# Moving the second LayerNorm's statistics into the attention loop, with the oT copy and the x1 store moved to other places in their queues

### What does this kernel compute?

```python
x = x + _layernorm(_L0_attn_ref(_layernorm(x, axis=-1), Wqkv, bqkv, Wo, bo), axis=-1)   # x: (8, 2048, 4096) f32
x = x + _layernorm(_L0_ffn_ref(_layernorm(x, axis=-1), up, down, perm), axis=-1)

# attention: D = 1024
qkv = einsum('bsc,cf->bsf', x, Wqkv) + bqkv ; q, k, v = three parts of 1024
attn = softmax(einsum('bqd,bkd->bqk', q, k) / sqrt(1024))
return einsum('bqd,dc->bqc', einsum('bqk,bkd->bqd', attn, v), Wo) + bo

# feed-forward: 16 heads of 256 columns, hidden size 1024
t = x[:, perm].reshape(rows, 16, 256)
t = einsum('bhm,hmd->bhd', gelu(einsum('bhd,hdm->bhm', t, up)), down)   # exact gelu
return t.reshape(rows, 4096)[:, unperm]
```

### Which lines change?

The per-row sums, mean, variance, rstd and -mean*rstd of LN3 are computed in the attention loop, on the tile x1b right after the residual add, instead of on x1c at the head of each feed-forward chunk; the small tensors (s1_3 to nmr3) become global so that both blocks see them. The Square of LN3 writes its elementwise output into pb2, which is free then. In the attention loop, the transposes of o move from the end of iteration t to the start of iteration t+1 on TensorE, and the copy of ps_at into oT moves from the middle of VectorE's iteration t to the start of its iteration t+1. The store of x1 moves from the SyncE queue to GpSimd's, behind the load of xr; SyncE keeps only the qt loads.

```diff
@@ attention, sync and gpsimd
                         d = sy.dma_start(out=qt[t % 2][:], in_=src)
                         sq[t % 2].inc(d, 16)
-                        if t >= 1:
-                            j = t - 1
-                            sy.wait_ge(s_x1.h, t)
-                            if j >= 2:
-                                sy.wait_ge(s_x1s[j % 2].h, 16 * (j // 2))
-                            d = sy.dma_start(out=x1_hh[j],
-                                             in_=x1b[j % 2][:])
-                            s_x1s[j % 2].inc(d, 16)
...
                         sxr[t % 2].inc(d, 16)
+                        if t >= 1:
+                            j = t - 1
+                            g.wait_ge(s_x1.h, t)
+                            if j >= 2:
+                                g.wait_ge(s_x1s[j % 2].h, 16 * (j // 2))
+                            d = g.dma_start(out=x1_hh[j], in_=x1b[j % 2][:])
+                            s_x1s[j % 2].inc(d, 16)
...
@@ attention, tensor
                     for t in range(T + 1):
+                        if t >= 1:
+                            tn.wait_ge(s_oe.h, t)
+                            tn.wait_ge(s_ae.h, AB * t)
+                            if t >= 2:
+                                tn.wait_ge(s_ote.h, t - 1)
+                            last = None
+                            for dt in range(8):
+                                last = tn.transpose(
+                                    ps_at[:, dt, :],
+                                    o_sb[:, dt * 128:(dt + 1) * 128], identG[:])
+                            s_ot.inc(last)
...
                             s_oa.inc(last1)
-                            tn.wait_ge(s_oe.h, t + 1)
-                            tn.wait_ge(s_ae.h, AB * (t + 1))
-                            last = None
-                            for dt in range(8):
-                                last = tn.transpose(
-                                    ps_at[:, dt, :],
-                                    o_sb[:, dt * 128:(dt + 1) * 128], identG[:])
-                            s_ot.inc(last)
@@ attention, vector
                     for t in range(T + 1):
+                        if t >= 1:
+                            v.wait_ge(s_ot.h, t)
+                            if t >= 3:
+                                v.wait_ge(s_pj.h, 8 * (t - 2))
+                            a = v.tensor_copy(oT[(t - 1) % 2][:], ps_at[:])
+                            s_ote.inc(a)
...
-                        if t < T:
-                            v.wait_ge(s_ot.h, t + 1)
-                            if t >= 2:
-                                v.wait_ge(s_pj.h, 8 * (t - 1))
-                            a = v.tensor_copy(oT[t % 2][:], ps_at[:])
-                            s_ote.inc(a)
...
                             s_x1.inc(a)
+                            v.wait_ge(s_x1.h, t)
+                            a = v.reduce_sum(s1_3[:, t - 1:t],
+                                             x1b[(t - 1) % 2][:], axis=AX.X)
+                            ach_v.rt(v, a)
+                            a = v.tensor_scalar(out=mean3[:, t - 1:t],
+                                                in0=s1_3[:, t - 1:t],
+                                                scalar1=1.0 / C, scalar2=None,
+                                                op0=ALU.mult)
+                            ach_v.rt(v, a)
+                            v.wait_ge(s_q3.h, t)
+                            v.tensor_mul(msq3[:, t - 1:t], mean3[:, t - 1:t],
+                                         mean3[:, t - 1:t])
+                            a = v.tensor_scalar(out=var3[:, t - 1:t],
+                                                in0=s2_3[:, t - 1:t],
+                                                scalar1=1.0 / C, scalar2=EPS,
+                                                op0=ALU.mult, op1=ALU.add)
+                            ach_v.rt(v, a)
+                            a = v.tensor_sub(var3[:, t - 1:t], var3[:, t - 1:t],
+                                             msq3[:, t - 1:t])
+                            s_v3.inc(a)
+                            v.wait_ge(s_r3.h, t)
+                            a = v.scalar_tensor_tensor(
+                                out=nmr3[:, t - 1:t], in0=mean3[:, t - 1:t],
+                                scalar=-1.0, in1=rstd3[:, t - 1:t],
+                                op0=ALU.mult, op1=ALU.mult)
+                            ach_v.rt(v, a)
@@ attention, scalar
                             s_nm.inc(a)
+                            s.wait_ge(s_x1.h, t)
+                            a = s.activation(pb2[(t - 1) % 2][:],
+                                             x1b[(t - 1) % 2][:], AF.Square,
+                                             accum_out=s2_3[:, t - 1:t])
+                            s_q3.inc(a)
+                            s.wait_ge(s_v3.h, t)
+                            a = s.activation(lnv3[:, t - 1:t], var3[:, t - 1:t],
+                                             AF.Ln)
+                            ach_s.rt(s, a)
+                            a = s.activation(rstd3[:, t - 1:t], lnv3[:, t - 1:t],
+                                             AF.Exp, scale=-0.5)
+                            s_r3.inc(a)
@@ feed-forward, scalar (the same sums go from VectorE's part, L743 to L770)
-                        for tl in range(FTS):
-                            tg = c * FTS + tl
-                            s.wait_ge(sxl.h, 16 * (c + 1))
...
-                            a = s.activation(scr3[:], x1c[:, tl, :],
-                                             AF.Square,
-                                             accum_out=s2_3[:, tg:tg + 1])
-                            ssq3.inc(a)
-                        s.wait_ge(sv3.h, FTS * (c + 1))
...
-                        s.wait_ge(sn3.h, c + 1)
+                        s.wait_ge(sxl.h, 16 * (c + 1))
```

More of the change, by code:

```diff
@@ L109, in build_program @@
         s_x1s = [Sem(gctx, nc, f"a_sx1s{i}") for i in range(2)]
+        s_q3 = Sem(gctx, nc, "a_sq3")
+        s_v3 = Sem(gctx, nc, "a_sv3")
+        s_r3 = Sem(gctx, nc, "a_sr3")
         sxl = Sem(gctx, nc, "f_sxl")
@@ L129, in build_program @@
         sost = [Sem(gctx, nc, f"f_sost{i}") for i in range(2)]
+        s1_3 = gctx.enter_context(nc.sbuf_tensor("s1_3", [128, T], F32))
+        s2_3 = gctx.enter_context(nc.sbuf_tensor("s2_3", [128, T], F32))
+        mean3 = gctx.enter_context(nc.sbuf_tensor("mean3", [128, T], F32))
+        var3 = gctx.enter_context(nc.sbuf_tensor("var3", [128, T], F32))
+        msq3 = gctx.enter_context(nc.sbuf_tensor("msq3", [128, T], F32))
+        lnv3 = gctx.enter_context(nc.sbuf_tensor("lnv3", [128, T], F32))
+        rstd3 = gctx.enter_context(nc.sbuf_tensor("rstd3", [128, T], F32))
+        nmr3 = gctx.enter_context(nc.sbuf_tensor("nmr3", [128, T], F32))
         qch_v = Sem(gctx, nc, "qch_v")
@@ L402, in _ @@
                         sxr[t % 2].inc(d, 16)
+                        if t >= 1:
[5 more added lines that the diff above has]
+                            s_x1s[j % 2].inc(d, 16)
+                    j = T - 1
+                    g.wait_ge(s_x1.h, T)
+                    g.wait_ge(s_x1s[j % 2].h, 16 * (j // 2))
+                    d = g.dma_start(out=x1_hh[j], in_=x1b[j % 2][:])
+                    s_x1s[j % 2].inc(d, 16)
+                    for ss in s_x1s:
+                        g.wait_ge(ss.h, ss.n)
                 @blk.tensor
@@ L614, in build_program @@
             s1p4 = E(nc.sbuf_tensor("s1p4", [128, FTS, G], F32))
[L615 to L622, removed]
             s1_4 = E(nc.sbuf_tensor("s1_4", [128, T], F32))
@@ L714, in _ @@
                             tg = c * FTS + tl
-                            s.wait_ge(ssq3.h, FTS * (c + 1))
                             if tg >= 1:
@@ L742, in _ @@
                     for c in range(NF):
[L743 to L771, removed]
                         for tl in range(FTS):
```

### Where does the old version spend its time?

The page is one execution under the profiler, slowest core; times in us unless marked ns, Lnnn a source line. Parts: engine busy times, 40 slices in busy tenths (PEclk is TensorE's granted clock), DMA queues, the critical chain, the costliest instruction groups (busy, mean ns, idle before and its releaser), DMA issues. The chain is left out here.

```text
span 2803.9 us, 25295 instructions; the slowest of 8 cores (2786.9 to 2803.9 us)
## 1 busy us (share of the span) xinstructions
PE 1719.0 (61%) x9433; PEld 906.3 (32%) x9600; DVE 646.3 (23%) x1384; ACT 870.1 (31%) x683; POOL 104.5 (4%) x201
## 2 busy tenths in 40 slices
PE   1225999999999026655656647626913950880692
PEld 1223444444444003222322323204512530550451
DVE  4552000000000002222322222233134124224323
ACT  4453000001100001121121121236555554554555
POOL 0000000000000000000000000000100100110010
PEclk9557999999999558887877878868966975995896
DMA  5441323333231971112112121152761764585282
GB/s 91 75 78 34 66 50 64 54 59 58 56 63 37 176 118 34 34 34 68 34 36 66 34 57 45 34 145 52 139 178 59 136 127 157 91 147 183 45 136 120
DMA packets 83270, 229.23 MB, mean 82 GB/s; under 512 B 38976, under 2 KB 51264, under 8 KB 68688
## 3 DMA queue, kind: packets, MB, share of 16 engines
q0 software_dynamic: 27920, 135.32, 28.6%
q1 hardware_dynamic: 55232, 92.29, 10.2%
HBM read 295.74 MB, written 62.91 MB: 128 GB/s over the span
## 5 line engine op out<-in xcount | busy, mean ns | idle before, releaser
L310 PE MATMUL ps_q<-h1T,wbuf 128*128 128x512 bf16 x3010 | 660.5, 379 | 3.4 <-issue 0.2
L310 PEld LDWEIGHTS ps_q<-h1T,wbuf 128*128 128x128 bf16 x3072 | 300.8, 98 | 362.9 <-issue 1.3
L418 PE MATMUL ps_s<-kT,qt 128*128 128x512 bf16 x501 | 139.9, 444 | 369.3 <-DMA qt<-q_scr 368.7
L709 ACT ACTIVATE midT<-ps_m 128x1024 bf16<-128x1024 f32 x256 | 248.4, 1021 | 213.9 <-PE ps_m L861 213.8
L488 DVE TENSOR_REDUCE negmax<-ps_s 128x1 f32<-128x2048 f32 x16 | 36.7, 2291 | 1025.0 <-PE ps_s L418 1025.0
L843 PE MATMUL ps_t<-identG,h 128*128 128x128 bf16 x512 | 43.2, 244 | 366.6 <-ACT h L699 354.8
L861 PE MATMUL ps_m<-h2T,up_sb 128*128 128x512 bf16 x968 | 240.2, 380 | 44.8 <-ACT midT L709 36.6
L878 PE MATMUL ps_f<-dn_sb,midT 128*128 128x256 bf16 x2048 | 233.4, 273 | 0.0
L434 PE MATMUL ps_p<-wo_sb,oT 128*128 128x512 bf16 x1002 | 224.0, 381 | 5.7 <-DVE oT L545 4.3
L878 PEld LDWEIGHTS ps_f<-dn_sb,midT 128*128 128x128 bf16 x2048 | 200.4, 98 | 36.0
L418 PEld LDWEIGHTS ps_s<-kT,qt 128*128 128x128 bf16 x512 | 55.4, 110 | 448.9 <-issue 408.3
(11 more groups left out here) (86 smaller groups left out, 1250.5 us busy)
## 6 DMA issues: line engine op xcount, KB each, us to landing
up_sb<-upw POOLq DMA_DIRECT2D x64, 512.0 KB, 6.8
dn_sb<-dnw POOLq DMA_DIRECT2D x64, 512.0 KB, 9.1
out<-outb SPq DMA_DIRECT2D x16, 2048.0 KB, 7.5
xb<-x POOLq DMA_DIRECT2D x16, 1024.0 KB, 8.5
xr<-x POOLq DMA_DIRECT2D x16, 1024.0 KB, 11.4
x_scr<-x1b SPq DMA_DIRECT2D x16, 1024.0 KB, 4.8
x1c<-x_scr SPq DMA_DIRECT2D x4, 4096.0 KB, 19.6
wbuf<-wq POOLq DMA_DIRECT2D x8, 1024.0 KB, 11.5
```

Of the source, the lines that this page charges most:

```text
L310: last = tn.matmul(ps_q[grp % 4][:], wbuf[fg % 2][:, ct, :], h1T[:, ct, s_i * 512:(s_i + 1) * 512], start=(ct == 0), stop=(ct == CT - 1))
L418: last = tn.matmul(ps_s[:, s_i * 512:(s_i + 1) * 512], qt[t % 2][:, dt, :], kT[:, dt, s_i * 512:(s_i + 1) * 512], start=(dt == 0), stop=(d ...
L709: a = s.activation(midT[gi % 2][:, 2 * q:2 * q + 2, :], ps_m[q % 2][:], AF.Gelu)
```

### How long did it take before?

| quantity | value |
|---|---|
| timed runs (2) | 2802.68 and 3008.56 us, median 2905.62 us |
| profiled execution, its own time | 2805.49 us |
| its span on the slowest core (core 6) | 2803.9 us (cores: 2786.9 to 2803.9) |
| TensorE matmuls busy | 1719.0 us, 61% |
| ScalarE busy | 870.1 us, 31% |
| VectorE busy | 646.3 us, 23% |
| mean granted TensorE clock, all cores | 0.815 to 0.823 of full speed |

### What did the forecast say?

The prediction took one ordered loop in attention to set a tile's period; 2804 us less 101 us (attention) and 89 us (feed-forward), plus 6 us (last tile), gave 2620 us; it forecast 2610 us, range 2570 to 2660 us.

### What happened to the run time?

Run time went down by 5.7%.

| | before | after |
|---|---|---|
| median of all timed runs (10 and 11) | 2805.4 us | 2646.47 us |
| ratio, 95% interval | | 0.943 [0.9417, 0.9443] |
| profiled execution, its own time | 2805.49 us | 2644.5 us |
| its span, slowest core | 2803.9 us | 2643.0 us (core 3) |
| TensorE matmuls, busy | 1719.0 us | 1729.0 us |

The time fell by 5.7%.

What follows compares the result with a forecast made beforehand.

Steps and rivals of the forecast that it cites:

- The mechanism: In attention, the query load is freed of its wait for the residual add, so the scores run under the normalization.
- the term for the end of attention: At the last attention tile: it pays its own LN3 tail, adding 6 us.
- The loop of a tile: In attention, one ordered loop per tile: about 51.5 us before, about 43 us after, 44.7 us with the slow start.
- a slow start: At the projection in attention: TensorE idles before it, adding 1.5 us per tile; without this the total is 2598 us.
- The sum: Whole kernel: 2804 - 101 - 89 + 6 = 2620 us.
- The chunk heads: In the feed-forward, each chunk loses 22.2 us of statistics on the path, times four 89 us.
- The attention loop: In attention, about 7 us saved in each of 15 tiles, 101 us.
- The rival: In attention, moved oT copy replaces query wait by one as long; tail costs 102 us against 89: 2817 us; slower, chance 0.02.

### Why was the prediction right, and where it fell short?

The forecast was 2610 us with a range of 2570 to 2660 us; measured were 2646 us, inside the range, near its upper end. The mechanism was right as well; the term for the end of attention was not.

**The main cause: the query load no longer waits for the residual sum.** The SyncE queue issued the load of the next query tile and the store of x1 in turns, and its wait for x1 held the load back, so that the scores started 18 us after TensorE's last work. The store on GpSimd's queue removes that wait. With this part alone the kernel took 2565.2 us against 2805.5 us; with this part undone in the changed kernel, 2732.6 us against 2644.5 us, so inside the change it is worth 88 us of the 161 us. The prediction named this wait and its release, and both runs bear it out. The timeline of the SyncE queue before shows the two issues:

```profile
1522.39 0.33 SPq L377 DMA_DIRECT2D x_scr<-x1b  x1
1522.87 0.36 SPq L370 DMA_DIRECT2D qt<-q_scr  x1
```

The query load is issued 0.48 us behind the x1 store, though by the kernel's own waits its buffer had been free since the scores of the tile two before it. The Trainium skill says in "DMA: Bandwidth & Descriptors" (Anatomy of one DMA) that DMA engines do not wait on semaphores, and that the issuing sequencer does so before it dispatches; the trace agrees, with these 0.48 us.

**The second cause: the feed-forward lost its statistics.** The time from the issue of the x1c load to the first normalization of a chunk fell from 48.1, 41.2, 41.8 and 42.2 us to 27.3, 21.8, 22.0 and 21.9 us, 80.3 us in sum, against 89 us forecast. With the statistics moved alone the kernel took 2736.0 us, 69.5 us less than before; attention took 20 us longer in that run, half of it behind the last eviction of o.

**The loop of a tile was right.** The forecast was 12.8 us from the eviction of o to the end of the residual add, 6.4 us of LN3, then the copy of the transposed o into oT, the projection with 1.5 us for a slow start, and attention times V: 44.7 us (the terms as written add up to 44.5 us). The timeline after shows 44.5 us in one tile, from the eviction of o at 1403.73 us to the next at 1448.22 us, and 45.1 us in the mean. The projection took 15.28 us instead of 13.98 us in that tile, and 16.91 us in the next. The windows of the kernel after (length, busy us and count of PE, PEld, DVE, ACT and POOL, granted clock, DMA share, GB/s) show why:

```profile
1412.70:1423.60 10.90, 0.00 (x0) 0.00 (x0) 8.30 (x9) 5.12 (x5) 1.06 (x2) 0.66 0.69 145
1423.70:1426.70 3.00, 3.00 (x9) 1.06 (x10) 2.06 (x2) 0.69 (x1) 0.00 (x0) 0.56 1.03 109
1426.70:1439.00 12.30, 12.30 (x62) 5.67 (x60) 5.31 (x14) 1.37 (x2) 0.00 (x0) 1.00 0.19 37
...
1468.20:1472.00 3.80, 3.80 (x10) 1.33 (x11) 2.14 (x3) 1.50 (x1) 0.00 (x0) 0.50 0.93 119
```

In the idle stretch before the projection the granted clock falls to 0.5 of full speed, 1.2 of 2.4 GHz, and the first 3 to 4 us of matmuls run at about half speed. The Trainium skill describes this in "TensorE: Matmul & The Clock Gate" (Part 1: The HAM clock gate), where activity releases a clock that is halved when TensorE is idle; the trace agrees, with 0.50 to 0.56 behind a wait of 11 us and 1.00 from there on.

**Where the sum fell short.** The sum gave 2620 us, and the forecast was put at 2610 us without a reason; the profiled execution took 2644.5 us. Three terms make up the 25 us to the sum:

- The end of attention, forecast at +6 us, measured at +17.6 us. The step that failed is "the last attention tile pays its own tail". From the last eviction of o to the load of x1c it took 39.4 us before (1816.59 to 1855.95) and 57.0 us after (1720.54 to 1777.54). That tile's own tail costs nothing: it runs beside the last x1 store and the end of the attention block, which waits for that store. From the issue of that store to the load of x1c 7.87 us pass after, and the same 7.87 us in the kernel with the store alone, which has no such tail. Two other things lengthen the end. The block ends later behind a store on GpSimd's queue: the load of x1c came 4.66 us after the store's issue before, on SyncE's queue, though the store itself landed after 4.4 us there and after 4.2 us here; what fills the other 3.7 us the trace does not show. And the last projection starts late: before, its matmuls began 6.2 us after the last eviction, under the normalization of the tile before; now the oT copy that it needs stands behind that tile's whole normalization and LN3 tail, and they begin 20.3 us after it, 14.1 us later. The prediction had the copy behind the tail in its loop, but not in the last tile, where no scores run meanwhile. The runs divide the 17.6 us: with the store alone on GpSimd's queue this stretch took 43.1 us (+3.7), with the statistics added 52.4 us (+9.3), with the moved transposes and copy added 57.0 us (+4.6). The timelines of the kernel before, of the kernel after, and of the kernel with the store alone show it:

```profile
1816.59 1.02 ACT L575 ACTIVATE o_sb<-ps_s 128x1024 bf16<-128x1024 f32 x1 [18.23 <-PE ps_s L468]
...
1822.76 6.87 PE L434 MATMUL ps_p<-wo_sb,oT 128*128 128x512 bf16 x23 [4.28 <-DVE oT L545]
...
1851.29 0.33 SPq L384 DMA_DIRECT2D x_scr<-x1b  x1
1855.95 0.37 SPq L646 DMA_DIRECT2D x1c<-x_scr  x1
```

```profile
1720.54 1.02 ACT L613 ACTIVATE o_sb<-ps_s 128x1024 bf16<-128x1024 f32 x1 [20.88 <-PE ps_s L488]
...
1740.82 15.42 PE L454 MATMUL ps_p<-wo_sb,oT 128*128 128x512 bf16 x64 [18.29 <-DVE oT L502]
...
1769.67 0.54 POOL L408 DMA_DIRECT2D x_scr<-x1b  x1 [35.19 <-DVE x1b L568]
...
1775.20 0.16 DVE L593 SCALAR_TENSOR_TENSOR nmr<-mean,rstd 128x1 f32<-128x1 f32 x1 [0.70 <-ACT rstd L646]
1777.54 0.36 SPq L688 DMA_DIRECT2D x1c<-x_scr  x1
```

```profile
1601.33 0.54 POOL L397 DMA_DIRECT2D x_scr<-x1b  x1 [21.61 <-DVE x1b L554]
...
1609.20 0.36 SPq L644 DMA_DIRECT2D x1c<-x_scr  x1
```

- The chunk heads, 80.3 us instead of 89 us. The statistics went as forecast, but the load of x1c that stays exposed took 21.8 us in the median after, against 19.6 us before, on the slowest core of each.
- The attention loop, 96.5 us between the first and the last eviction of o instead of 101 us: there are 14 distances with a projection in them, not 15, at 6.9 us each.

**What the prediction did not see.** Two of the three parts work against the first. With the store moved alone, a tile takes 34.2 us, because the projection runs right behind the scores while VectorE and ScalarE still normalize. The LN3 statistics added to this lengthen the tile to 42.6 us: inside the projection TensorE waits for an eviction by VectorE, which now comes behind the residual add, the LN3 tail and the row maximum. That stop grows from 1.85 to 8.78 us in the tiles compared, and the matmuls behind it start at a granted clock of 0.50 instead of 1.00. This costs more than the feed-forward gives back: 2603.0 us against 2565.2 us. The moved transposes and oT copy take the projection's start from behind the scores to behind the LN3 tail: 2644.5 us against 2603.0 us, 2.5 us in each of 14 tiles and 4.6 us at the end. What they cost without the statistics no run shows. With the store still on SyncE's queue both are nearly harmless in the loop, since the LN3 tail and the copy end about when the query tile lands, before the scores are done; the statistics even save 69.5 us there, and moving the transposes and the copy as well changed 2736.0 to 2732.6 us. The forecast took the order of the change as one path, with the 6.4 us tail and the copy on it, and so had the time of the whole nearly right; but it did not ask what the loop would take without them, and so could not say that the store alone is the faster change.

**The rival.** That the oT copy behind the tail would replace the query wait by one just as long (2817 us) is half true: it makes a wait of 11.03 us before the projection where there were 18.03 us before the scores, and 6.9 us a tile remain as gain (52.0 to 45.1 us).

### What carries over to other kernels?

When a wait is taken out of a loop, cost every other part of the change against the loop as it is then: work that was free under the old wait (6.4 us of statistics behind an 18 us wait) lies on the path once the wait is gone. A queue that issues loads and stores in turns passes the store's wait on to the next load; look at which instruction was issued right before a late load. Count the last iteration by itself: the copy behind the long chain made the last projection start 14.1 us later, where no scores were left to run meanwhile.

### What did the runs show of the hardware?

The same 39 matmuls took 8.79 us after 1.85 us of idleness (a granted clock of 1.00 in another tile of that kernel, behind a like stop of 1.69 us), and 11.37 us after 8.78 us, with 0.50 over the first 3.3 us. So a stop of 8.78 us cost some 2.6 us more than its length; behind a stop of 8.42 us in another tile they took 10.42 us, 1.6 us more.

The last x1 store, 1 MB, landed 4.4 us after its issue on SyncE's queue (kernel before) and 4.1 to 4.2 us after it on GpSimd's, in the three kernels that have it there. The load of x1c, first of the next block, came 4.66 us after that issue in the first case and 7.87 us in the other three, so the block ended 3.2 us later behind GpSimd's store, for a reason that no run shows.

The load of x1c, 4 MB, had medians between 16.7 and 22.0 us on the slowest core: 19.6 us in the kernel before, 16.7 us with the statistics alone, 21.4 to 22.0 us in the kernel after and the other three. The queue that stored x1 does not order these: with the store on SyncE's queue there are 16.7, 19.6 and 21.4 us. How close together the eight cores issue this load, each counted from its own start, does order them. For the second load the eight issues lie within 25.1 us with the statistics alone (16.7 us), within 16.2 us before (2079.70 to 2095.90 us; 19.6 us), and within 9.4 to 11.7 us in the other four (21.4 to 22.0 us; in the kernel after 1984.34 to 1995.05 us). That the cores slow each other's loads would explain this, but no run changes the distance alone, so the cause is not shown.
